# Attention in quads of heads, with the next batch's front inside the cross attention

### Which function is being tuned?

```python
# per batch, 16 heads of 32 channels
qkv = layernorm(x) @ qkv_w.T                    # then rotary on q and k
y = concat(sdpa(q[:6], k[:6], v[:6]),           # causal, 1/sqrt(32)
           hyp_attn(q[6:10], k[6:10], v[6:10]), # scores 1/(eps + arccosh distance)
           sdpa(qn[10:], kn[10:], v[10:]))      # normed q and k
x = x + y @ proj_w.T + proj_b
q, k, v = layernorm(x) @ Wq + bq, ctx @ Wk + bk, ctx @ Wv + bv
att = scale * q @ k.T                           # 224 x 750 for each head
att = softmax(att * mask - 1e10 * (1 - mask))
x = x + (att @ v) @ Wo + bo
x = x + experts(layernorm(x))
```

### What does the change do?

TensorE now works on quads: four heads of one tile. Four self or cross score matmuls go to the four row groups and to four PSUM banks, and four weighing matmuls to the four column groups of one bank (ps_o), which ScalarE copies out after each quad. The cross scores of a quad come in two halves of 375 positions, and the mask works on half a row of two heads. The ring for cross rows still has six rows; for self attention it is cut into 8 + 8 short rows. q_m becomes q_s, without the zeros. All of the front goes through one PSUM bank (ps_y). The next batch's front is placed by tables (FRONT_PE, FRONT_DVE, FRONT_ACT) between the steps of this batch's cross quads; six of the eight key groups are there, two in the middle. The last cross quad and the output projection of a batch move into the next batch's middle. The root of the norms moves from ScalarE to GpSimd, and the stores to another queue. The first front and the last cross quads have nothing beside them. The experts are not touched.

```diff
+SELF_QUADS = [UNITS[u][:1] + (UNITS[u][1] // 4,) for u in range(0, NU, 4)]
...
+QKV_ORDER = (0, 1, 3, 4, 2, 5)
...
+NRING, NSELF = 6, 8
...
+FRONT_PE = {(0, 2): ("qkv", 0), (1, 0): ("qkv", 1), (1, 2): ("qkv", 2), (2, 0): ("qkv", 3), (2, 2): ("keys", 0),
+            (3, 0): ("keys", 1), (3, 2): ("qkv", 4), (4, 0): ("qkv", 5), (4, 2): ("keys", 2), (5, 0): ("keys", 3),
+            (5, 2): ("turn_qk", 0), (5, 3): ("turn_qk", 1), (6, 0): ("turn_qk", 2), (6, 1): ("turn_qk", 3),
+            (6, 2): ("turn_qk", 4), (6, 3): ("turn_qk", 5), (7, 0): ("keys", 4), (7, 2): ("keys", 5)}
+FRONT_DVE = {(0, 1): [("rotate", 0)], (1, 0): [("rotate", 1)], (1, 1): [("add_squares", 0), ("rotate", 2)],
+             (2, 0): [("add_squares", 1), ("rotate", 3)], (2, 1): [("add_squares", 2)],
+             (3, 0): [("add_squares", 3), ("close_sums", 0)], (4, 0): [("factors", 0)],
+             (4, 1): [("scale_qk", 0), ("scale_qk", 1)], (5, 0): [("scale_qk", 2), ("scale_qk", 3)],
+             (5, 1): [("keys_turned", 0)], (6, 1): [("keys_turned", 1)]}
+FRONT_ACT = {(2, 2): ("keys_out", 0), (3, 0): ("keys_out", 1), (3, 2): ("values", 0), (4, 0): ("values", 1),
+             (4, 2): ("keys_out", 2), (5, 0): ("keys_out", 3), (5, 2): ("turned", 0), (6, 0): ("turned", 2),
+             (6, 1): ("turned", 3), (6, 3): ("turned", 5), (7, 0): ("keys_out", 4), (7, 2): ("keys_out", 5)}
 
...
-        q_m = sb("q_m", [P, H + N_HYP, S])
+        q_s = sb("q_s", [P, KC + 1, S])
...
+        ring = sb("ring", [TT, NRING, SC])
+        flat = ring[:].rearrange("p i n -> p (i n)")
+        neg_s = flat[:, 0:NSELF * S].rearrange("p (i n) -> p i n", i=NSELF)
+        prob = flat[:, NSELF * S:2 * NSELF * S].rearrange("p (i n) -> p i n", i=NSELF)
...
-        ps_o = [psum(f"ps_o{i}", [P, 512]) for i in range(2)]
+        ps_o = psum("ps_o", [P, 512])
+        ps_y = psum("ps_y", [P, 512])
...
+            def qkv(b, n):
+
+                j = QKV_ORDER[n]
+                t, part = j // 3, j % 3
+                pe.wait_ge(in_ready.sem, in_ready.at(b, t + 1))
+                if n in (1, 2, 3):
+                    pe.wait_ge(rot_parts.sem, rot_parts.at(b, n))
+                elif n == 4:
+                    pe.wait_ge(k_ready.sem, k_ready.at(b, 2))
+                elif n == 5:
+                    pe.wait_ge(vs_ready.sem, vs_ready.at(b, 1))
+                for kc in range(KC):
+                    mm = nc.tensor.matmul(ps_y[0:TT, :], act_t[:, kc, t * TT:(t + 1) * TT],
+                                          w_qkv[:, kc, part * D:(part + 1) * D],
+                                          start=(kc == 0), stop=(kc == KC - 1))
+                mm.then_inc(qkv_done.sem, 1)
+
+            def keys_group(b, g):
...
+            def self_scores(b, s):
+                t, c = SELF_QUADS[s]
+                nk = (t + 1) * TT
+                if s == 0:
+                    pe.wait_ge(arg_ready.sem, arg_ready.at(b, N_HYP * NT))
+                else:
+                    pe.wait_ge(s_shifted.sem, s_shifted.at(b, 4 * s))
+                for i in range(4):
+                    rows = head_rows_of(i)
+                    mm = nc.tensor.matmul(bank[i][0:TT, 0:nk], q_s[rows, c, t * TT:(t + 1) * TT],
+                                          keys_t[rows, c, 0:nk], start=True, stop=True)
+                mm.then_inc(s_done.sem, 1)
+
+            def self_turn(b, s):
+                t, c = SELF_QUADS[s]
+                pe.wait_ge(p_ready.sem, p_ready.at(b, 4 * s + 4))
+                if s >= 1:
+                    pe.wait_ge(pt_ready.sem, pt_ready.at(b, TURNS[s]))
+                for j in range(t + 1):
+                    for i in range(4):
+                        mm = nc.tensor.transpose(ps_t[j][0:TT, i * TT:(i + 1) * TT],
+                                                 prob[:, (4 * s + i) % NSELF, j * TT:(j + 1) * TT], ident[0:TT, 0:TT])
+                    mm.then_inc(p_tr.sem, 1)
+
+            def self_weigh(b, s, prev):
+                t, c = SELF_QUADS[s]
+                pe.wait_ge(pt_ready.sem, pt_ready.at(b, TURNS[s + 1]))
+                if s >= 1:
+                    pe.wait_ge(so_ready.sem, so_ready.at(b, s))
+                elif prev is not None:
+                    pe.wait_ge(co_ready.sem, co_ready.at(prev, NQ))
+                for j in range(t + 1):
+                    for i in range(4):
+                        h = 4 * c + i
+                        mm = nc.tensor.matmul(out_rows(i), v_s[:, j, h * HD:(h + 1) * HD],
+                                              prob_s[:, s % 2, j, i, :], start=(j == 0), stop=(j == t))
+                mm.then_inc(pv_done.sem, 1)
+
+            def cross_scores(b, q, part):
+
+                t, c = q % NT, q // NT
+                if part == 1 or q >= 1:
+                    pe.wait_ge(cs_masked.sem, cs_masked.at(b, 4 * q + 2 * part))
+                for i in range(4):
+                    rows = head_rows_of(i)
+                    mm = nc.tensor.matmul(bank[i][0:TT, 0:HC], q_t[rows, c, t * TT:(t + 1) * TT],
+                                          k_t[rows, c, part * HC:(part + 1) * HC], start=True, stop=True)
+                mm.then_inc(cs_done.sem, 1)
+
+            def cross_turn(b, u):
+                pe.wait_ge(cp_ready.sem, cp_ready.at(b, u + 1))
+                for i in range(2):
+                    if u >= 1:
+                        pe.wait_ge(cpt_ready.sem, cpt_ready.at(b, 2 * u - 1 + i))
+                    for j in range(3):
+                        o = (3 * i + j) * CT
+                        mm = nc.tensor.transpose(ps_t[i][0:CT, j * TT:(j + 1) * TT], ring[:, u % NRING, o:o + CT],
+                                                 ident[0:TT, 0:TT])
+                    mm.then_inc(cp_tr.sem, 1)
+
+            def cross_weigh(b, q):
+
+                if q >= 1:
+                    pe.wait_ge(co_ready.sem, co_ready.at(b, q))
+                else:
+                    pe.wait_ge(so_ready.sem, so_ready.at(b, NQ))
+                for j in range(NC):
+                    if j % 3 == 0:
+                        pe.wait_ge(cpt_ready.sem, cpt_ready.at(b, 8 * q + 6 + j // 3 + 1))
+                    for i in range(4):
+                        h = q // NT * 4 + i
+                        mm = nc.tensor.matmul(out_rows(i), v_c[:, j, h * HD:(h + 1) * HD],
+                                              prob_t[0:CT, i, j * TT:(j + 1) * TT], start=(j == 0),
+                                              stop=(j == NC - 1))
+                mm.then_inc(cpv_done.sem, 1)
+
...
+            def fill(b, s, prev):
+
+                if s in (1, 2) and prev is not None:
+                    cross_out(prev, s - 1)
+                elif 3 <= s < 3 + NC - 1:
+                    values_group(b, s - 3, prev)
+
...
+                    hyp_scores(b, t)
+                if prev is not None:
+                    last_quad(prev)
+                for s in range(NQ + 2):
+                    if s < N_SDOT // 4:
+                        self_scores(b, s)
+                    fill(b, s, prev)
+                    if 1 <= s <= NQ:
+                        if s == 1 and prev is not None:
+                            pe.wait_ge(act_ready.sem, act_ready.at(prev, 3 * NT))
+                        self_turn(b, s - 1)
+                    if s >= 2:
+                        self_weigh(b, s - 2, prev)
+                turn_sums()
+                values_group(b, NC - 1, prev)
...
+                for q in range(NQ):
+                    if q >= 2:
+                        cross_weigh(b, q - 2)
+                    front(following, q, 0)
+                    cross_scores(b, q, 0)
+                    if q >= 1:
+                        cross_turn(b, 4 * q - 4)
+                    front(following, q, 1)
+                    if q >= 1:
+                        cross_turn(b, 4 * q - 3)
+                    cross_scores(b, q, 1)
+                    front(following, q, 2)
+                    if q >= 1:
+                        cross_turn(b, 4 * q - 2)
+                    front(following, q, 3)
+                    if q >= 1:
+                        cross_turn(b, 4 * q - 1)
...
+            middle(0, None)
+            with pe.Fori(0, B - 1) as b:
+                cross(b, b + 1)
+                middle(b + 1, b)
...
+            def masked(b, q, part, pair):
+
+                t = q % NT
+                u = 4 * q + 2 * pair
+                cols = slice(part * HC, (part + 1) * HC)
+                dve.wait_ge(cs_done.sem, cs_done.at(b, 2 * q + part + 1))
+                if u >= NRING and part == 0:
+                    dve.wait_ge(cp_tr.sem, cp_tr.at(b, 2 * (u + 2 - NRING)))
+                nc.vector.scalar_tensor_tensor(ring[:, u % NRING:u % NRING + 2, cols], ps_s[pair][0:TT, :, 0:HC],
+                                               1.0 / SQRT_HD, spread(mask[:, t, cols], 1, 2), ALU.mult, ALU.mult)\
+                    .then_inc(cs_masked.sem, 1)
+
+            def shifted(b, u):
+
+                t = cross_unit(u)[0]
```

(180 more changed lines are left out.)

620 lines of the change are left out of this document (285 added, 335 removed).

### What did one profiled run look like?

The page is one execution under the profiler, slowest core; times in us unless marked ns, Lnnn a source line. Parts: engine busy times, 40 slices in busy tenths (PEclk is TensorE's granted clock), DMA queues, the critical chain, the costliest instruction groups (busy, mean ns, idle before and its releaser), DMA issues. The chain is left out here.

```text
span 3422.0 us, 41292 instructions
## 1 busy us (share of the span) xinstructions
PE 2836.3 (83%) x12584; PEld 1562.4 (46%) x12584; DVE 1985.4 (58%) x5674; ACT 1200.6 (35%) x3125; POOL 1119.6 (33%) x1100
## 2 busy tenths in 40 slices
PE   6899899898988998998988468888787878787667
PEld 3465555554654655555546234333333333333223
DVE  3564655545635636555456356666676767676544
ACT  2353344333523533443335113233232323233222
POOL 2002001011011020010110126466666676667565
PEclk9999999999999999999999679999899999999888
DMA  4000000000000000000000139798989899989898
GB/s 145 19 2 12 19 12 1 19 12 4 16 12 19 2 12 19 13 1 19 7 1 1 57 121 354 262 359 327 373 319 370 322 371 334 373 321 369 307 385 332
DMA packets 156974, 515.00 MB, mean 150 GB/s; under 512 B 16848, under 2 KB 27088, under 8 KB 156720
## 3 DMA queue, kind: packets, MB, share of 16 engines
q0 software_dynamic: 129024, 469.82, 36.4%
q1 hardware_dynamic: 24192, 36.95, 3.2%
q10 hardware_dynamic: 3504, 5.19, 0.5%
HBM read 504.56 MB, written 7.34 MB: 150 GB/s over the span
## 5 line engine op out<-in xcount | busy, mean ns | idle before, releaser
L1228 PE MATMUL e_ps_out<-e_rows,e_diag 128*128 128x512 f32 x1792 | 889.9, 646 | 284.1 <-issue 163.7
L1185 POOL DMA_INDIRECT e_rows<-in_experts,e_idx x896 | 909.1, 1015 | 465.9 <-issue 270.0
L1228 PEld LDWEIGHTS e_ps_out<-e_rows,e_diag 128*128 128x128 f32 x1792 | 361.8, 208 | 764.6 <-issue 647.5
L1346 DVE CUSTOM_DVE_ANT_0 e_rows<-e_rows,xn_all 128x512 f32<-128x512 f32 x896 | 568.0, 688 | 180.8 <-DMA e_rows<-in_experts,e_idx 127.7
L1408 ACT ACTIVATE e_diag<-ident_f,e_weight 128x128 f32<-128x128 f32 x896 | 286.3, 390 | 534.0 <-DVE e_weight L1357 211.0
L832 POOL TENSOR_TENSOR rstd<-var_eps,minus_half 112x2 f32<-112x2 f32 x16 | 11.5, 718 | 1163.2 <-DVE var_eps L518 1163.2
L689 DVE SCALAR_TENSOR_TENSOR ring<-ps_s,mask 112x750 f32<-112x750 f32 x256 | 239.8, 937 | 120.6 <-PE ps_s L447 120.6
L459 PE MATMUL ps_t<-ident,ring 112*125 112x112 f32 x1536 | 244.3, 298 | 32.8 <-ACT prob_t L796 32.8
L796 ACT COPY prob_t<-ps_t 125x336 f32<-125x336 f32 x512 | 199.9, 444 | 197.8 <-PE ps_t L459 197.8
L699 DVE CUSTOM_DVE_ANT_0 ring<-ring,mask_bias 112x750 f32<-112x750 f32 x256 | 240.9, 941 | 47.9 <-DVE ring L689 47.9
L788 ACT ACTIVATE ring<-ring,neg_max 112x750 f32<-112x750 f32 x256 | 237.3, 927 | 53.8 <-DVE neg_max L699 52.7
(11 more groups left out here) (159 smaller groups left out, 3260.2 us busy)
## 6 DMA issues: line engine op xcount, KB each, us to landing
e_rows<-in_experts,e_idx POOLq DMA_INDIRECT x896
ctx_t<-in_ctx_t SPq DMA_DIRECT2D x8, 1500.0 KB, 6.4
e_w_q<-in_ffn_wq SPq DMA_DIRECT2D x16, 256.0 KB
x_in<-in_x SPq DMA_DIRECT2D x8, 448.0 KB, 3.7
x_dram<-x ACTq DMA_DIRECT2D x8, 448.0 KB, 3.2
out<-acc SPq DMA_DIRECT2D x14, 256.0 KB
w_qkv<-in_w_qkv_t SPq DMA_DIRECT2D x1, 3072.0 KB, 21.5
acc<-x_dram SPq DMA_DIRECT2D x1, 3072.0 KB, 11.3
```

The costliest lines, as they stand in the source:

```text
L1185: pool.indirect_dma_start(rows[:, v % RING, k, :], None, table[:, :], bass.IndirectOffsetOnAxis(ap=idx[:, e:e + 1], axis=0))\
L1228: mm = nc.tensor.matmul(ps_out[t % 2][:], diag[:, HU * (v % ND) + k, :], rows[:, v % RING, k, D:], start=(s == 0 and k == 0), stop=(s == S ...
L1346: last = nc.vector.tensor_tensor_reduce(down, down, xn_all[:, t, :], 1.0, 0.0, ALU.mult, ALU.add, hidden[:, b, k:k + 1])
```

### What were the times without the change?

| what | value |
|---|---|
| time, median of 3 runs | 3410.72 us |
| the profiled execution: its time, its span | 3423.9 us, 3422.0 us |
| attention, 0 to 1910 us: TensorE busy | 1688.13 us, granted clock 0.94 |
| attention: VectorE, ScalarE, GpSimd busy | 1029.07, 759.88, 188.88 us |
| first 60 us (loading and the first front): TensorE busy | 39.72 us |
| experts, 1910 to 3422 us: TensorE, VectorE, GpSimd busy | 1148.12, 956.31, 930.71 us |

### What did the forecast say?

TensorE was taken to bound the attention, busy 1688 of 1910 us. Loading, first front, middles, merged stages and last cross summed to 1756 us, 154 less; full overlap would gain about 240; 3215 us lies between, range 3120 to 3310.

### Did it help?

Change in run time: -3.1%.

With the change the kernel takes 3307.7 us (median of 9 runs, 3286.09 to 3318.02) against 3410.58 us before (10 runs). The ratio is 0.969, 95% interval 0.967 to 0.971: faster by 3.1%, about 103 us. The profiled execution has a span of 3303.7 us against 3422.0 us. The attention ends at 1804 us (start 1800.27 of the last output projection plus its 3.66), where it ended near 1906 us before: 102 of the 118 us between the two profiled executions lie there. The other 16 us are in the experts, which were not changed, and the profiled execution before was some 13 us longer than its median. The granted clock over the span is 0.874; it was 0.916.

The account below looks back on a forecast made before the run.

Parts of the forecast that it names:

- The merged stage: Cross quads with the next batch's front between them: 66 + 41 = 107 us of TensorE work, 120 us with waits.
- Scores and weighing: In the cross stage, four heads side by side were given 35 instead of 49 us of TensorE work a batch.
- The wait chain through six ring rows: In cross quads, a second pair's mask waits for the previous quad's first rows: about 12 us a quad, near TensorE's 13.4.
- The middle: Self-attention stage, taking over two key groups, the last quad and the output projection: about 88 us a batch.
- the middle gains from shorter scores and weighing: In the middle, shorter scores and weighing save time; no separate size given, only about 88 us for the whole.
- The last step, the mean of two sums: Whole kernel: 3215 us, placed between the results of two estimates of the attention's gain, 154 and about 240 us.
- The first sum: Attention: 45 loading and tail + 75 first front + 704 middles + 840 merged + 92 last cross, about 1756 us, 154 less.
- The second sum: Attention: if the four groups really overlap and waits fill, a batch is nearer 198 us and the gain about 240.
- The way to the other side: Front: one bank and fixed engine order add 30 us a batch, kernel about 3465 us; chance of slower 0.07.

### Why was the prediction right in direction and short in size?

The prediction was 3215 us, faster, with a range of 3120 to 3310; measured were 3307.7, at the edge. It forecast 195 us less, and 103 came.

**The main cause of the gain.** Four heads side by side take time off TensorE: eight score records take 0.90 instead of 1.52 us, 24 weighing records about 0.68 instead of 1.34. With the heads placed as before and all else as changed (a kernel that computes wrong heads with the same instructions), a batch takes 248.5 us instead of 218.4, 19 of these 30 us in the middle and 11 in the merged stage of cross quads and next front. Like for like, the saving is seen in the middle: its own work (self attention, values, output projection, two key groups) went from about 100 us to about 85, while front, cross and the last quad together went from about 136 to 134 (estimates from the rows).

**What the interleaving does.** It keeps the cross stage and the front from getting longer. With quads throughout but the front alone behind the cross stage a batch takes 249.3 us: the cross stage with quads 101.6 instead of some 89 before, since each quad waits for the ring and for the exponential, and the front 65.2 instead of 51.7, since all of it goes through one bank. Interleaved, each fills the other's waits. The kernel took 3582 us with the old placing and 3539 us with the front alone, against 3429 us for the kernel before on the same chip. Both keep the one bank and the quads' chain through six ring rows; what either part would do to the old kernel by itself is not shown.

**The merged stage came out by luck.** Forecast 120 us, measured 119.2, from two errors that cancel. The forecast had TensorE's work at 107 us, worked out from the whole cross stage; but the last quad's turns and two weighings, about 8 us, run in the middle, and TensorE was busy 100.3 us. The waits were 19.0 us where 13 were allowed. Scores and weighing were well sized: forecast to fall from 49 to 35 us a batch, they fell to 31 (127.6 + 120.4 us over eight batches). The wait chain through six ring rows was named by the forecast: mask after turn after exponential. It is the strongest brake that was found: with eight rows (and one bias in place of three, to make room) the kernel takes 0.938 of the kernel before and the stage 102.9 us.

**The clock was missing.** The forecast took its durations from a kernel with a granted clock of 0.94 in the attention. The changed kernel has 0.86 in the merged stage: behind waits of about 1 us that come back in each quad, groups run at the lower level, a key group for 5.37 us instead of 2.79. Matmuls on the identity put into the waits brought it back to 0.97 and the stage to 110.5 us, and the kernel to 0.953 of the one before, with more work. The Trainium skill, TensorE: Matmul & The Clock Gate, section Part 1 on the clock gate, says that the throttled state is the default and activity releases it; these runs agree. The two brakes overlap: with eight ring rows and nothing added the merged stage was also at 0.97, so there the clock fell because of the waits for the ring.

**The middle was the mis-sized term.** Forecast about 88 us, measured 98.7 on average of seven (from the starts of the stages in the trace). The step "the middle gains from shorter scores and weighing" held, by about 15 us. Too low was what the middle takes over: the last quad's block alone is 14.6 us, and without it, in the kernel with the front alone, the middle took 82.5 us. The forecast gave the parts of its 88 us no sizes, so how far waits were left out of them stays open: TensorE is idle 17.2 us there. The longest wait is 4.19 us at one quad of self attention, for a shift that VectorE does behind a reciprocal of the hyperbolic heads; VectorE itself had waited 5.32 us for GpSimd before that reciprocal. With the clock at 0.95 the middle still took 97.6 us, so the clock explains little of it. That the hyperbolic chain over GpSimd and VectorE sets this stage is read from the waits, not tested.

**The last step, the mean of two sums, failed.** The first sum gave 1756 us of attention, hence about 3257; measured were 1804. Of the 48 us more, the seven middles make 75 more and the seven merged stages 15 less (1516 us, from 175 to 1691, instead of 1456); loading, the first front, the first middle and the last batch are 12 less (288 instead of 45 + 75 + 88 + 92 = 300). The second sum, 198 us a batch "if the four groups really overlap and the waits fill", moved the forecast a further 42 us down to 3215. The groups overlap, but the waits did not fill: 218.4 us. With eight rows a batch takes 202.5 us (the mean of six, from 276.2 to 1491.2 us), near that sum.

**The way to the other side**, the single front bank making TensorE wait at each step, was small where the front is interleaved: idle time in front of the q, k, v groups, the key groups and the front's turns is 41.2 us in all batches (20.0, 10.7 and 10.5), 5 a batch where 30 would have made the kernel slower. With the front alone the same waits are 122.2 us (49.6, 38.1 and 34.5), so the mechanism is real and the interleaving hides it.

### What carries over to other kernels?

Side by side matmuls free the engine; interleaving gives it something to do in the waits that then show. Here undoing either cost about 30 us a batch. When a change moves work over the border of two stages, compare the same work and not the same stage name, and price the moved work in the stage that receives it. When work is grouped wider (pairs to quads), count the buffers in whole groups: a ring of one and a half groups puts a turn and an exponential into the chain of each group. When TensorE gets faster than its partners, look at the granted clock by stage: a wait that comes back in each step costs its own length and slower matmuls behind it.

### What did the runs show of the hardware?

- Waits of about 1 us that come back in each quad brought the granted clock of a stage down to 0.86 (idle 19.0 of 119.2 us), and to 0.73 in the cross stage of quads alone (idle 23.7 of 101.6). With added matmuls (idle 13.4 of 110.5) or eight ring rows (14.1 of 102.9) it was 0.97. Idle time alone does not order the stages, though: the middle with fewer heads side by side had 0.84 with only 11.5 idle of 118.4 us. Why is open.
- At one such place the granted clock was 1.00 before the waits (1.03 and 0.96 us) and 0.50 in the 5.16 us behind them.
- Useless matmuls of 64 columns in waits made the kernel 1.7% faster; 4 of them (8 records) take 1.02 us at the full clock.
- Eight score records of 375 columns on 32 rows take 1.52 us in two row groups and 0.90 in four; 48 weighing records of 112 columns take 2.49 us in two column groups and 1.36 in four. Sixteen score records of 112 columns take 1.82 us in one row group and 0.66 in four, 2.8 times as fast. The Trainium skill, TensorEngine Tiling (Array Packing), section PSUM Bottleneck, warns that the way out of PSUM can become the limit after such a gain; here the wait for the mask that reads the scores from PSUM rose from 23.9 to 75.4 us, but most of it came from the ring's rows, and fell to 17.1 with eight of them.
